# Adding the causal mask of a score maximum on VectorE instead of TensorE

### What is the reference?

```python
xn = _layernorm(x)
# attention: q, k, v with biases, rotary embedding on q and k
attn = einsum('bikgd,bjkd->bkgij', qg, k) * scale
attn = where(tril(ones((t, t))), attn, finfo(dt).min)
p = softmax(attn.astype(float32)).astype(dt)
out = einsum('bkgij,bjkd->bikgd', p, v).reshape(b, t, H * D) @ Wo
# experts: softmax router, top 2
h = silu(einsum('bsh,ehi->besi', xn, w_gate)) * einsum('bsh,ehi->besi', xn, w_up)
moe = einsum('besh,bse->bsh', einsum('besi,eih->besh', h, w_down), combine)
shared = (silu(xn @ sw_gate) * (xn @ sw_up)) @ sw_down * sigmoid(xn @ shared_gate_w)
x = x + out + moe + shared
```

### What does the change do?

The second product on a diagonal tile is gone. VectorE's maximum of such a tile becomes one operation that adds a mask from SBUF to the whole width of the tile, writes the sum back into the bank and writes the maximum out of its accumulator; a semaphore increment of VectorE, which nobody waits for, stands ahead of it. The mask tile grows from 128 to 512 columns (zeros, then the triangle), and to make room two small staging tiles move into parts of another tile, with a wait for their store before that tile's first use. The model that fixes the order counts a diagonal score product without the mask's 128 columns; the lengths of the maxima in it stay.

```diff
--- before.py
+++ after.py
@@ -107,8 +107,7 @@
         kind = step[0]
         if kind in ("score", "max"):
             w = width(step[2], step[3])
-            diag = P if step[3] == BLOCKS[step[1]][1] else 0
-            return w + diag if kind == "score" else 160 + 2.5 * w
+            return w if kind == "score" else 160 + 2.5 * w
         if kind in ("escore", "exp"):
             w = BLK - first_query(step[1], step[2])
             return w if kind == "escore" else 120 + 2.0 * w
@@ -304,7 +303,7 @@
         h_lo = sb("h_lo", [P, F_RING, SUB], F32R)
         ident = sb("ident", [P, P], BF16)
         ident_f = sb("ident_f", [P, P], F32)
-        mask_m = sb("mask_m", [P, P], BF16)
+        mask_m = sb("mask_m", [P, BLK], BF16)
         wo = sb("wo", [P, KT, HID], BF16)
         w_r = sb("w_r", [P, KT, 2, LOGITS], F32R)
         w_rf = sb("w_rf", [P, KT, LOGITS], F32)
@@ -341,7 +340,7 @@
         order = sb("order", [P, E], F32)
 
         taken, left, pick = (o_sb[:, n * P:(n + 1) * P].rearrange("p (n e) -> p n e", e=E) for n in range(3))
-        c_t = sb("c_t", [P, 2, P], F32)
+        c_t = [o_sb[:, 3 * P:4 * P], o_sb[0:NT, P:2 * P]]
 
 
 
@@ -392,7 +391,7 @@
         causal_ok = sem("causal_ok")
         pv_done = sem("pv_done")
         c_ready, qte_ready = sem("c_ready"), sem("qte_ready")
-        mx_ok = sem("mx_ok")
+        mx_ok, diag_go = sem("mx_ok"), sem("diag_go")
         o_copied = sem("o_copied")
         rec_ok, div_ok = sem("rec_ok"), sem("div_ok")
         gu_full = sem("gu_full")
@@ -543,8 +542,8 @@
             sp.wait_ge(s_cc, 2)
 
             sp.dma_start(scr_e.rearrange("c i (e j) t -> (c i e) j t", e=E),
-                         c_t[:, 0, :].unsqueeze(1).broadcast_to([P, EPT, P])).then_inc(s_csaved, 16)
-            sp.dma_start(scr_g.rearrange("c (i t) -> (c i) t", t=P), c_t[0:NT, 1, :]).then_inc(s_csaved, 16)
+                         c_t[0].unsqueeze(1).broadcast_to([P, EPT, P])).then_inc(s_csaved, 16)
+            sp.dma_start(scr_g.rearrange("c (i t) -> (c i) t", t=P), c_t[1]).then_inc(s_csaved, 16)
             sp.wait_ge(s_csaved, 32)
             for c in range(2):
                 load_weights(sp, c, c)
@@ -743,6 +742,9 @@
                         act.wait_ge(pv_done, turn * n_values + values_so_far + P_RING // GROUP)
 
                         act.wait_ge(on_ok, turn * n_blocks + b + 1)
+                        if b == 0:
+
+                            act.wait_ge(s_csaved, 32)
                         nc.scalar.copy(o_sb[:, :], ps_o[:, :]).then_inc(o_copied, 1)
                     if step[0] == "tanh":
 
@@ -930,8 +932,8 @@
             nc.vector.tensor_scalar(gate[:, 1, :], gate[:, 0, :], 1.0, 0.25, ALU.add, ALU.mult).then_inc(s_cx, 1)
 
             dve.wait_ge(s_ct, 1)
-            nc.vector.tensor_copy(c_t[:, 0, :], ps_d[:, 0, 0:P]).then_inc(s_cc, 1)
-            nc.vector.tensor_copy(c_t[0:NT, 1, :], ps_d[0:NT, 0, P:2 * P]).then_inc(s_cc, 1)
+            nc.vector.tensor_copy(c_t[0], ps_d[:, 0, 0:P]).then_inc(s_cc, 1)
+            nc.vector.tensor_copy(c_t[1], ps_d[0:NT, 0, P:2 * P]).then_inc(s_cc, 1)
 
 
             nc.vector.engine_nop().then_inc(m_free, M_BANKS)
@@ -957,10 +959,17 @@
                 for step in steps:
                     if step[0] == "max":
                         _, b, i, kb, h = step
+                        w = width(i, kb)
 
                         dve.wait_ge(m_full, turn * m_slots + n_m + 1)
-                        nc.vector.tensor_reduce(mx[:, i % TPB, h, kb:kb + 1], ps_m[:, n_m % M_BANKS, 0:width(i, kb)],
-                                                AX.X, ALU.max).then_inc(m_free, 1)
+                        if kb == BLOCKS[b][1]:
+                            dve.sem_inc(diag_go, 1)
+                            nc.vector.tensor_tensor_reduce(ps_m[:, n_m % M_BANKS, 0:w], ps_m[:, n_m % M_BANKS, 0:w],
+                                                           mask_m[:, BLK - w:BLK], 1.0, NEG, ALU.add, ALU.max,
+                                                           mx[:, i % TPB, h, kb:kb + 1]).then_inc(m_free, 1)
+                        else:
+                            nc.vector.tensor_reduce(mx[:, i % TPB, h, kb:kb + 1], ps_m[:, n_m % M_BANKS, 0:w],
+                                                    AX.X, ALU.max).then_inc(m_free, 1)
                         n_m += 1
                     if step[0] == "negate":
                         b = step[1]
@@ -1117,9 +1126,7 @@
 
                         pe.wait_ge(m_free, turn * m_slots + n_m + 1)
                         mm = pe.matmul(bank, q_st[:, half, i * P:(i + 1) * P],
-                                       k_z[:, half, h, kb * BLK:kb * BLK + w], start=True, stop=kb < qb)
-                        if kb == qb:
-                            mm = pe.matmul(bank[:, w - P:w], ident[:, :], mask_m[:, :], start=False, stop=True)
+                                       k_z[:, half, h, kb * BLK:kb * BLK + w], start=True, stop=True)
                         mm.then_inc(m_full, 1)
                         n_m += 1
                     if step[0] == "turn_max":
@@ -1300,7 +1307,7 @@
         "tables": tables.astype(bf16),
         "ident": np.eye(P, dtype=np.float32).astype(bf16),
         "ident_f": np.eye(P, dtype=np.float32),
-        "mask_m": above.astype(bf16),
+        "mask_m": np.concatenate([np.zeros((P, BLK - P), np.float32), above], axis=1).astype(bf16),
         "order": np.arange(E, 0, -1, dtype=np.float32),
     }
```

### Where does the old version spend its time?

How to read it: one execution, slowest core, us unless ns; L and a number is a source line. 1 busy time by engine, 2 the same in 40 slices (tenths; PEclk the granted TensorE clock), 3 DMA queues, 4 the chain that set the end, 5 groups by cost and what they waited for, 6 DMA issues and landing times.

```text
span 686.6 us, 16340 instructions
## 1 busy us (share of the span) xinstructions
PE 610.5 (89%) x4344; PEld 426.0 (62%) x4418; DVE 556.0 (81%) x1231; ACT 456.1 (66%) x1000; POOL 283.2 (41%) x367
## 2 busy tenths in 40 slices
PE   3451699999999999999997999999999999999983
PEld 1221478757755586666775688568555676666772
DVE  6999699989989999898522999999898989896224
ACT  3564153485488848888883543873888668888873
POOL 2586255424513253233362555235223442323562
PEclk9785799999999999999998999999999999999996
DMA  8636510100000000300002001000100001100027
GB/s 256 197 115 207 157 25 1 32 17 1 1 32 2 18 2 1 70 1 18 1 2 83 8 2 33 16 2 1 32 1 17 2 2 45 27 13 5 2 75 249
DMA packets 32944, 30.44 MB, mean 44 GB/s; under 512 B 13488, under 2 KB 26176, under 8 KB 32848
## 3 DMA queue, kind: packets, MB, share of 16 engines
q1 hardware_dynamic: 31712, 24.92, 12.1%
q0 software_dynamic: 1136, 4.39, 2.3%
HBM read 19.99 MB, written 8.66 MB: 42 GB/s over the span
## 4 chain that ended last, share of the span: by engine, by line
PE 75%; DVE 13%; issue 5%; DMA 3%; ACT 1%; SPq 0%; POOL 0%; DVEq 0%; POOLq 0%; ACTq 0%
PE ps_gu L1192 18%; PE ps_e L1145 17%; PE ps_m L1119 17%; PE ps_d L1209 13%; PE ps_o L1162 6%; DVE mx L962 3%; DVE prob L844 3%; PE ps_m L1122 2%; DMA scr_y<-room 1%; DMA scr_g<-c_t 1%; DMA room<-scr_y 1%; DVE stats L806 1%; PE ps_m L1173 1%; PE ps_m L1132 1%; DVE qte L851 1%
## 5 line engine op out<-in xcount | busy, mean ns | idle before, releaser
L962 DVE TENSOR_REDUCE mx<-ps_m 128x1 f32<-128x512 f32 (+3 forms) x640 | 370.1, 606 | 44.9 <-PE ps_m L1122 25.1
L736 ACT ACTIVATE prob<-ps_e 128x512 bf16<-128x512 f32 (+3 forms) x640 | 317.9, 533 | 57.1 <-PE ps_e L1145 46.3
L1119 PE MATMUL ps_m<-k_z,q_st 128*128 128x512 bf16 (+3 forms) x598 | 207.1, 354 | 7.7 <-issue 3.6
L1192 PE MATMUL ps_gu<-x_c,w_gu 128*128 128x256 f32 x1088 | 205.1, 314 | 3.5 <-DVE room L1018 2.5
L1145 PE MATMUL ps_e<-qte,k_z 128*128 128x512 bf16 (+3 forms) x610 | 198.7, 349 | 2.6 <-DVE mx L962 0.6
L658 POOL TENSOR_TENSOR room<-room,c_c 128x256 f32<-128x256 f32 x136 | 99.5, 732 | 245.7 <-DVE room L1010 231.3
L1192 PEld LDWEIGHTS ps_gu<-x_c,w_gu 128*128 128x128 f32 x1088 | 159.5, 193 | 17.9 <-DVE room L1018 3.3
L1209 PE MATMUL ps_d<-w_dn,h_hi 128*128 128x256 f32 x544 | 138.5, 338 | 0.0
L664 POOL TENSOR_TENSOR h_lo<-room,h_hi 128x256 fp32r<-128x256 f32 x136 | 99.3, 731 | 64.2 <-ACT h_hi L758 63.5
L750 ACT ACTIVATE room<-ps_gu 128x256 f32<-128x256 f32 x136 | 52.3, 384 | 71.8 <-PE ps_gu L1192 71.2
L1209 PEld LDWEIGHTS ps_d<-w_dn,h_hi 128*128 128x128 f32 x544 | 93.3, 192 | 9.6 <-issue 0.5
(11 more groups left out here) (119 smaller groups left out, 331.7 us busy)
## 6 DMA issues: line engine op xcount, KB each, us to landing
x_c<-scr_x SPq DMA_DIRECT2D x10, 256.0 KB, 2.7
room<-in_wdn POOLq DMA_DIRECT2D x4, 544.0 KB, 4.8
scr_y<-room SPq DMA_DIRECT2D x8, 256.0 KB, 2.0
room<-in_wgu SPq DMA_DIRECT2D x3, 544.0 KB, 5.9
k_z<-in_wgu SPq DMA_DIRECT2D x3, 544.0 KB, 8.3
q_st<-scr_q SPq DMA_DIRECT2D x20, 64.0 KB, 2.5
k_z<-scr_k SPq DMA_DIRECT2D x20, 64.0 KB, 2.6
c_c<-scr_e SPq DMA_DIRECT2D x10, 128.0 KB, 2.5
```

Source lines behind the costliest of these rows:

```text
L736: nc.scalar.activation(prob[:, n_x % P_RING, off:], ps_e[:, n_x % E_BANKS, off:], ACT.Exp, scale=SCALE).then_inc(e_exp, 1)
L962: nc.vector.tensor_reduce(mx[:, i % TPB, h, kb:kb + 1], ps_m[:, n_m % M_BANKS, 0:width(i, kb)], AX.X, ALU.max).then_inc(m_free, 1)
L1119: mm = pe.matmul(bank, q_st[:, half, i * P:(i + 1) * P], k_z[:, half, h, kb * BLK:kb * BLK + w], start=True, stop=kb < qb)
L1192: mm = pe.matmul(ps_gu[:, tile % GU_BANKS, g, :], w_gu[half_w][:, k, g, t, :], x_c[:, c % 2, k, :], start=(k == 0 and half_w == 0), stop=( ...
```

### How fast was the old version?

| | before |
|---|---|
| time, median of 3 runs | 691.39 us (690.18 to 691.68) |
| span of the profiled execution, first to last instruction | 686.6 us |
| mean granted TensorE clock | 0.957 |
| busy TensorE / weight loads | 610.5 us (89%) / 426.0 us (62%) |
| busy VectorE | 556.0 us (81%) |
| busy ScalarE | 456.1 us (66%) |
| busy GpSimd | 283.2 us (41%) |
| chain that ended last | TensorE 75%, VectorE 13%, issue 5%, DMA 3% |
| mask products (L1122) | 256, 219 ns each by the median |
| VectorE idle before its maxima (L962), released by L1122 | 25.1 us |

### Faster or slower?

Run time went up by 1.9%.

The changed kernel takes 703.53 us (median of 4 runs, 702.32 to 706.21) against 691.15 us before (again the median of 4); the ratio is 1.0191, with a 95% interval of 1.0165 to 1.0217. It is slower by 1.9%.

What follows compares the result with a forecast made beforehand. The prediction took TensorE and VectorE as both nearly full in the dense stages, TensorE holding most of the chain of waits. 691 - 14 (mask products) + 22 (slower maximum, fixed order) = 699 us, range 680 to 722.

Steps and rivals of the forecast that it cites:

- the 22 us that the prediction put on: About 20 of 31 us added on VectorE expected to reach the end, plus a little lost to the fixed order.
- Mask products: about 0.055 us each, 14 us in all: TensorE's queue: 256 removed mask products at 0.055 us each take off 14 us, nearly all on the path.
- The fused maximum occupies VectorE for 0.12 us more: 256 diagonal maxima on VectorE: accumulator write and increment add 0.12 us each, 31 us, some 27 in dense stages.
- The increment: VectorE's extra semaphore increment ahead of each diagonal maximum, counted with the accumulator's write in the 0.12 us.
- The fixed order: Order of steps doesn't know the longer maximum, so a little is lost; no separate size given.
- The other side: Fused operation at most 0.04 us over the reduction: VectorE's slack takes it, about 679 us; chance of faster 0.34.

### Why was the prediction right, and where its steps were not?

**The sum.** The prediction took 14 us off TensorE for the mask products, put 22 us on for the slower maximum on VectorE, and came to 699 us with a range of 680 to 722. Measured were 703.5 us, a ratio of 1.0191 (1.0165 to 1.0217). Direction and range held. The parts, each by a run (differences of ratios, times 691 us): leaving out the mask products, and nothing else, gave 679.9 us, 10 us less than before; with the fused maximum and its increment in their place and the order of steps unchanged the kernel took 696.7 us, 15 us more than that; and with the new order of steps it took 703.5 us, 8 us more again. -10 + 15 + 8 = 13 us, each part good to 2 to 4 us. So the near hit is in part luck: the 22 us that the prediction put on stood for work on VectorE, and in their place came 15 us of late handovers and 8 us of another order.

**The main cause.** The kernel got slower because the maximum in its new form hands each diagonal bank over later, which costs 15 us, more than the 10 us that the mask products gave back, and because the new order of steps costs 8 us on top. With the order kept, TensorE waited 46.9 us for score banks with the fused maximum (31.0 behind it and 15.9 behind the plain one) and 24.2 us with plain reductions and no mask product. With the mask product and the plain reduction kept and only the order changed, the kernel took 702.5 us. The moved staging tiles and the wider mask were not run alone; in the traces the loop starts within 0.7 us of the same time with and without them.

**Mask products: about 0.055 us each, 14 us in all.** Right as a mechanism, and a little large: taking them away, with a plain reduction left behind, saved 10 us in the order of before and 13 us in the new one. Both savings are uncertain by 3 to 4 us. Reading the cost from the start of one product to the start of the next (150.65 to 150.70), and not from the 219 ns that the row names, was what made that step good.

**The fused maximum occupies VectorE for 0.12 us more.** This step failed in its mechanism. The prediction expected the reads, the write and the accumulator of the new operation to be work on VectorE, and VectorE to run out of idle time under 31 us of added work. Its busy time rose by 10.6 us in all (556.0 to 566.6), and in the stretch of 200 to 300 us it stayed at 89.9 of 100. The first instruction is 11 to 19 ns longer than the reduction, and the 141 ns of the accumulator's read overlap what comes behind: after 100 of the 256 reads the next operation started at the same time as the read. What the new form has is delay at both ends. VectorE starts 190 ns after the product's end where it started 38 ns after it, and the bank comes free some 70 ns later (216 + 141 against 287 ns at 128 columns). With two banks in turn, and TensorE going through its steps in a fixed order, a late bank holds up what stands behind it: TensorE's waits for a score bank were 46.9 us with the fused maximum and 24.2 us with the plain reduction, both in the order of before and with no mask product. That the size came out near (15 us measured against 22 forecast) is luck, since the work that was to make it was not there.

**The increment.** The prediction put it down as part of the 0.12 us of work. With the increment put ahead of a plain reduction, and nothing else changed, the kernel went from 689.4 to 696.4 us, and VectorE's start behind an awaited product from 38 to 149 ns. The wait for the full bank had moved from the operation to the increment, which shows in the traces as an instruction of the sequencer, 21 ns long: it starts 42 ns after the product's end, and the reduction 108 ns after it starts (148 ns for the fused operation). The other 8.5 us are the fused operation's: the later release by its accumulator's read, and what is left of the later start. Which of these two makes how much was not measured. Leaving out the increment alone, with the fused operation kept, was not tried.

**The fixed order.** The prediction said that a little is lost because the order doesn't know the longer maximum. It missed that the order itself changes: the model no longer counts the mask's 128 columns, and so puts the experts' work earlier. Of the 68 expert tiles of a turn 67 and 68 are behind when the last two blocks of attention do their last scores, where it had been 62 and 66. So attention's last part stands alone: 8.4 us from the last expert product to the last value product, where it had been 0.2 us. In the first 4 us of this tail ScalarE was busy for 3.82 us and TensorE for 3.16, read from the kernel with mask products in the new order, whose tail is as long as the changed kernel's to 0.1 us. Holding the experts back by one constant removed the tail and brought the same kernel from 702.5 to 696.6 us, not to 691: about half of the order's cost came back, and the rest stays open. Part of what came back can be the granted clock of TensorE. With the tail, in the new order with the mask product, it was 0.81 from 370 to 375 us, where TensorE was busy for 3.14 of the 5 us, and 0.50 from 375 to 390 us; from 380 to 390 us it was 0.97 with the experts held back and 1.00 before. The second turn's first work ran at 0.50 for 10 us with the tail, for 3.5 us with the experts held back and for 5.5 us before. An estimate from these times and the expert products' 214 ns at 0.50 and 119 ns at 1.00: some 3 us of what came back, and some 2 us of what the order costs. No run sets this apart from the idle time itself.

**The other side.** The way to a faster kernel was a fused operation at most 0.04 us longer than the reduction, for 679 us. In VectorE's time the operation met that condition, with 11 to 19 ns more, and the kernel was slow all the same: by the prediction's own terms this should have been the 679 us case, and the direction was right for another reason than the one given. 679.9 us came out only with no mask product, no fused operation, no increment and the order of before.

### What carries over to other kernels?

An operation that is as short as the one it replaces can still cost, if it starts later after its wait or signals later. Here it was 11 to 19 ns longer, started 190 ns after the product's end in place of 38, and cost 15 us with its increment. So between two engines that share few buffers, count from the producer's end to the release of the buffer, not the busy time. Where a model fixes the order of all steps, an edit to one length is a second change; run it apart from the first, with the kernel's instructions left as they were, before you judge either. And look at who is left alone at the end of a loop turn: here the balance was off by a few tiles, and in the new order with the mask product TensorE was busy for 6.30 of the 9 us from 366 us, against 216.5 of the 220 us from 80 us.

### What did the runs show of the hardware?

Where the wait sat on a semaphore increment of VectorE, with the operation behind it, that operation started later: 149 ns (plain reduction) or 190 ns (fused operation) after the product's end, against 38 ns with the wait on the reduction itself. The increment started 42 ns after the product's end, and the operation 108 or 148 ns after the increment's start. The sequencer's instruction took 21 ns in the trace, so its length doesn't tell the delay:

```profile
L966 DVEq EVENT_SEMAPHORE  x256: 21/21/21, 72.5 to 644.6; - x128
```

The accumulator's read (141 ns) started 216 ns after the fused operation of 128 columns (median) and didn't hold up an independent operation behind it: behind 100 of the 256 reads the next operation started together with the read. But the bank was handed back only at the read's end: the weight load of TensorE's next score product, when it had waited for it, started 53 ns after the read's end, as it did 53 ns after the end of a plain reduction in the kernel before.
